# A recommendation tower on one core: ring fills moved between one-hot units, and the last tile's layers run in two halves of 64 rows

## The chip, the cores and the metric

The kernel runs on one core of a Trainium2 chip. The metric is device time in microseconds (us). Before the change three runs took 115.43 us at the median (112.62 to 117.65). The trace is of one profiled execution, which took 114.22 us.

## The reference

```python
e = stack([tbl_f[ids[:, f]] for f in range(26)], axis=1)   # (512, 26, 128), float32
x = concatenate([dense[:, None, :], e], axis=1)            # 27 slots of 128 per batch row
inter = einsum('bfd,bgd->bfg', x, x)                       # 27 x 27 products per batch row
z = concatenate([dense, inter[:, iu, ju]], axis=1)         # the 351 pairs above the diagonal
h = concatenate([z, dense], axis=1)                        # 607 columns
h = relu(h @ W_top1 + b_top1)                              # 512
h = relu(h @ W_top2 + b_top2)                              # 256
y = h @ W_top3                                             # (512, 1)
```

512 batch rows, 26 embedding tables (one of 125000 rows, nine of 12500, the rest of 1250 or 1000), all float32.

## The kernel before

The batch is four tiles of 128 rows. Each engine has one program, written by hand; semaphores order them.

**Embeddings, transposed.** Everything that the pair products read lies in `xt` with the feature dimension on the partitions. Nine tables of 1000 rows are not gathered but multiplied: VectorE makes one-hot matrices (L519), and TensorE multiplies them with the table, split in a high part that ScalarE makes (L361, L364) and a low part that VectorE makes (L502). A *unit* is one such table (units 0 to 2) or two (units 3 to 5); it has 8 steps. Unit 3 fills banks 2 and 3 of `xps`, unit 4 the two banks of `gps`, unit 5 (tables 7 and 8) bank 2 of `xps` for tiles 0 and 1, and its *rest* (8 steps, each a stage of its own later) bank 3 for tiles 2 and 3. Sixteen tables are gathered by GpSimd in 64 chunks (L341) into a ring of 32, and four chunks are a *group*: four transposes on TensorE (L660), then one copy by ScalarE (L373). Group g belongs to tile g // 4. One more table (`single`) and the dense features are transposed too (L655, L650). Units 0 to 2, single, dense and the groups take banks 0 and 1 of `xps` in turn: a fill waits until ScalarE has copied out the fill that had the bank before. ScalarE copies in the order of the fills, and makes the high parts of a unit's tables ahead of the copy of the unit before it.

**Pair products and layers.** A *part* (t, g) is 32 small matmuls (L683, 64 records in the trace) for 8 of the 32 columns of each quadrant of 32 batch rows; it needs group g of tile t in `xt`, copied. After four parts comes *z*: VectorE transposes the products (L535, three instructions), and VectorE (L540, L544) and ScalarE (L440, two) put the pairs together. *pairs* are three transposes on TensorE (L700) and a copy of the result (L550 or L411). *hidden1* (t, n) is one matmul with the dense features (L721) and three with the pairs (L725), for 128 of the 512 outputs; *hidden2* (t, n) four matmuls (L747); *output* two (L755). Each has a copy with bias and relu behind it (VectorE L564, ScalarE L425), and `mps` has one bank for each of the two engines, used in turn. A float32 matmul that isn't a transpose has two records in the trace. For the last tile, the first layer is cut differently: `last dense` goes ahead (L731), and each of three chunks of pairs is multiplied as it comes (L737).

**The order** is two lists that all engines walk through: `FIRST_ITEMS` (fills up to unit 5) and `STAGES` (all behind it). They set what stands next to what on each engine.

Of the kernel before, what the change touches and what calls it, by code (L numbers as in the profile page):

```python
# [6 lines left out]
P = 128  # L7
# [30 lines left out]
def slot_of(n):  # L38
# [28 lines left out]
STAGES = [("rest", 0), ("rest", 1), ("part", 0, 0), ("rest", 2), ("part", 0, 1), ("rest", 3), ("rest", 4), ("part", 0, 2),  # L67
          ("rest", 5), ("rest", 6), ("part", 0, 3), ("z", 0), ("rest", 7), ("group", 6), ("group", 7),
# [4 lines left out]
          ("part", 2, 2), ("hidden1", 1, 3), ("hidden2", 1, 0), ("group", 11), ("hidden2", 1, 1), ("part", 2, 3), ("z", 2),  # L73
          ("output", 1), ("group", 12), ("pairs", 2), ("hidden1", 2, 0), ("part", 3, 0), ("hidden1", 2, 1),
          ("hidden1", 2, 2), ("hidden1", 2, 3), ("group", 13), ("hidden2", 2, 0), ("part", 3, 1), ("hidden2", 2, 1),
          ("group", 14), ("output", 2), ("part", 3, 2), ("last dense", 3), ("last group", 15), ("part", 3, 3), ("z", 3),
          ("last pairs 0", 3), ("last pairs 1", 3), ("last pairs 2", 3),
          ("last hidden1 0", 3), ("last hidden1 1", 3), ("last hidden1 2", 3),
          ("hidden2", 3, 0), ("hidden2", 3, 1), ("output", 3)]
# [6 lines left out]
for what, g, *_ in STAGES:  # L86
# [29 lines left out]
def build(nc, dense, gather_ids, onehot_ids, tables, single_table, sixteen_tables, w_dense, w_pairs, b1, w2, b2, w3, out):  # L116
# [6 lines left out]
    with ExitStack() as ctx:  # L123
# [46 lines left out]


# [34 lines left out]
        def products(t):  # L206
            return xps[:, 2:4] if t % 2 else gps

# [46 lines left out]
        mlp_items = [("pairs", stage[1]) if stage[0] == "last pairs 0" else stage for stage in STAGES  # L255
# [13 lines left out]
        def hidden1_copied(t, n):  # L269

            if t == TILES - 1:
# [4 lines left out]
        def last_hidden(n):  # L276
            return gps[:, n % 2, n // 2 * P:(n // 2 + 1) * P]

        @block.sync
        def _(sp):  # L280
# [33 lines left out]
            sp.wait_ge(*copied(filled("output", TILES - 1) - 1))  # L314
# [31 lines left out]
        def _(act):  # L346
# [19 lines left out]
            def copy_xps(i):  # L366
# [15 lines left out]
                else:  # L382
                    nc.scalar.copy(dense_t[:], home[:, 0].rearrange("d (t b) -> d t b", b=P))
# [24 lines left out]
            def pairs_out(t):  # L408
                if bank_of("pairs", t) == ACT_BANK:
                    act.wait_ge(mps_filled, filled("pairs", t))  # L410
                    nc.scalar.copy(pairs_t[:], mps[0:CHUNK, ACT_BANK, 0:K_CHUNKS * P].rearrange(  # L411
                        "p (c b) -> p c b", b=P)).then_inc(mps_act, 1)

            def last_pairs_out(t, c):
                if c == 0 and bank_of("pairs", t) == ACT_BANK:
                    act.wait_ge(mps_filled, filled("pairs", t))
                    nc.scalar.copy(pairs_t[:, c, :], mps[0:CHUNK, ACT_BANK, 0:P]).then_inc(mps_act, 1)
                elif c == 1:
                    act.wait_ge(last_pairs_filled, 1)
                    nc.scalar.copy(pairs_t[:, c, :], xps[0:CHUNK, 0, 0:P]).then_inc(last_pairs_act, 1)  # L420

            def hidden_out(name, r, n, h, bias):
                if bank_of(name, r, n) == ACT_BANK:
                    act.wait_ge(mps_filled, filled(name, r, n))
                    nc.scalar.activation(h[:, n, 0:P], mps[:, ACT_BANK, 0:P], ACT.Relu,  # L425
                                         bias=bias[:, n:n + 1]).then_inc(mps_act, 1)

            def last_hidden1_out(t):
                for n in range(1, N1, 2):
                    act.wait_ge(last_filled, 2)  # L430
                    nc.scalar.activation(h1[:, n, 0:P], last_hidden(n), ACT.Relu, bias=b1_sb[:, n:n + 1]).then_inc(last_act, 1)
# [10 lines left out]
            def output_out(r):  # L442
                if bank_of("output", r) == ACT_BANK:
                    act.wait_ge(mps_filled, filled("output", r))
                    nc.scalar.copy(y[:, r * P:(r + 1) * P], mps[0:1, ACT_BANK, 0:P]).then_inc(mps_act, 1)

            act.wait_ge(biases_loaded, 48)
            for stage, t, *n in STAGES:
# [6 lines left out]
                elif stage == f"last hidden1 {K_CHUNKS - 1}":  # L455
                    last_hidden1_out(t)
                elif stage == "pairs":
                    pairs_out(t)
                elif stage in LAST_PAIRS:
                    last_pairs_out(t, LAST_PAIRS[stage])  # L460
# [8 lines left out]
        def _(dve):  # L469
# [36 lines left out]
            for u, unit in enumerate(UNITS):  # L506
# [5 lines left out]
                width = len(unit) * BATCH  # L512
                for k in range(ROWS_PER_PART):
# [5 lines left out]
                    nc.vector.tensor_scalar(onehot[:, step % ONEHOT_RING, 0:width], ids_of(u), row_id[:, k:k + 1],  # L519
# [7 lines left out]
            def interactions(t):  # L527
# [4 lines left out]
                blocks = products(t)[:, :, 0:Q_PER_BANK * N_SLOTS].rearrange("p h (q j) -> p j h q", j=N_SLOTS)  # L532
# [14 lines left out]
            def pairs_out(t):  # L547
                if bank_of("pairs", t) == DVE_BANK:
                    dve.wait_ge(mps_filled, filled("pairs", t))
                    nc.vector.tensor_copy(pairs_t[:], mps[0:CHUNK, DVE_BANK, 0:K_CHUNKS * P].rearrange(  # L550
                        "p (c b) -> p c b", b=P)).then_inc(mps_dve, 1)

            def last_pairs_out(t, c):
                if c == 0 and bank_of("pairs", t) == DVE_BANK:
                    dve.wait_ge(mps_filled, filled("pairs", t))
# [264 lines left out]
```

## Time and profile before

| | |
|---|---|
| median of three runs | 115.43 us (112.62 to 117.65) |
| profiled execution | 114.22 us |
| its span, first to last instruction | 112.5 us |
| TensorE busy | 90.9 us, 81% of the span |
| VectorE, ScalarE, GpSimd busy | 52.7, 44.8, 70.9 us |
| mean granted TensorE clock | 0.970 |

The trace's times count from the start of the span. A timeline row merges like instructions that follow each other: start, duration, engine, line, what is written and read, how many records, and in brackets how long the engine had stood idle before and what ended that. A matmul's duration includes the time until its result has landed, so rows overlap, and the next item's start tells when an item was through. The program has four stretches: to 24 us tables arrive and units 0 to 2 are made; to 53 units 3 to 5; to 102 parts, z and layers of tiles 0 to 2; then tile 3's layers, to 110.9.

### The profile page before, as it was taken

To read this page: it belongs to the slowest core of one execution; us is meant where nothing else is said; L and a number is where in the kernel's file an instruction comes from. 1 tells how busy PE (TensorE), PEld (TensorE's weight loads), DVE (VectorE), ACT (ScalarE), POOL (GpSimd) and SP (SyncE) were. 2 spreads that over 40 slices of the span, in tenths; PEclk is the share of its full clock that TensorE was granted. 3 is DMA by queue.
4 is the path that set the end of the run, shared out by engine and by line. 5 is a ranking of instruction groups with operands and counts; after the bars stand their busy time and mean duration, and the time that the engine had idled before them with its cause. 6 is when DMAs were issued, how large, how long until landed. Compare 5 with 4: busy or idle time off the path is not lost.

```text
span 112.5 us, 3385 instructions
## 1 busy us (share of the span) xinstructions
PE 90.9 (81%) x1492; PEld 76.6 (68%) x1492; DVE 52.7 (47%) x106; ACT 44.8 (40%) x78; POOL 70.9 (63%) x78
## 2 busy tenths in 40 slices
PE   0019998947999399799998589999996799983892
PEld 0017775726787388599987479978894699772880
DVE  4068898969989558960006015321017201106221
ACT  5049186689463894532006012331334003322030
POOL 5777787777777777877776777677767770000000
PEclk9999999998599999999999999999999859999999
DMA  0399999999999995111222121213212220000000
GB/s 12 90 303 242 274 262 290 224 235 225 233 227 249 235 224 155 50 47 47 70 58 54 48 74 53 48 47 73 55 47 52 63 54 23 6 6 0 0 6 1
DMA packets 5503, 12.54 MB, mean 112 GB/s; under 512 B 2014, under 2 KB 2142, under 8 KB 5488
## 3 DMA queue, kind: packets, MB, share of 16 engines
q1 hardware_dynamic: 3312, 7.86, 27.9%
q0 software_dynamic: 2176, 4.46, 16.2%
q8 instruction: 12, 0.20, 0.8%
q14 instruction: 3, 0.02, 0.1%
HBM read 12.31 MB, written 0.00 MB: 109 GB/s over the span
## 4 chain that ended last, share of the span: by engine, by line
PE 45%; DMA 16%; issue 12%; ACT 12%; DVE 11%; SPq 2%; ACTq 0%; DVEq 0%
DMA table<-tbl 15%; PE mps L725 8%; PE mps L747 7%; PE xps L683 6%; PE xps L631 4%; PE xps L630 4%; PE xps L660 4%; DVE onehot L519 4%; PE mps L721 3%; PE gps L683 3%; ACT mps L364 3%; DVE table_lo L502 3%; ACT table_hi L361 2%; ACT xt L378 2%; PE gps L737 2%
## 5 line engine op out<-in xcount | busy, mean ns | idle before, releaser
L341 POOL DMA_INDIRECT rows<-sixteen_tables,row_of x64 | 65.3, 1020 | 19.5 <-issue 18.9
L519 DVE TENSOR_SCALAR onehot<-ids_sb,row_id 125x512 fp32r<-125x512 int16 (+1 forms) x48 | 26.7, 619 | 4.9 <-DMA ids_sb<-onehot_ids 3.2
L606 PE MATMUL xps<-onehot,table_hi 125*128 125x512 f32 x24 | 9.0, 502 | 8.3 <-ACT table_hi L353 7.9
L630 PE MATMUL xps<-onehot,table_hi 125*128 125x256 f32 (+1 forms) x48 | 15.7, 351 | 0.0
L631 PE MATMUL xps<-onehot,table_lo 125*128 125x256 f32 (+1 forms) x48 | 15.1, 338 | 0.0
L564 DVE TENSOR_SCALAR h<-mps,b_sb 128x128 f32<-128x128 f32 x10 | 3.5, 351 | 24.0 <-PE mps L725 15.3
L373 ACT COPY xt<-xps 128x512 f32<-128x512 f32 (+2 forms) x17 | 9.4, 576 | 10.4 <-PE xps L660 10.3
L660 PE MATMUL xps<-ident,rows 128*128 128x128 f32 x64 | 9.6, 277 | 4.9 <-ACT xt L378 2.3
L606 PEld LDWEIGHTS xps<-onehot,table_hi 125*128 125x128 f32 x24 | 5.5, 233 | 10.7 <-issue 8.7
L725 PE MATMUL mps<-pairs_t,wp 117*128 117x128 f32 x72 | 11.1, 294 | 0.9 <-DVE pairs_t L550 0.9
L660 PEld LDWEIGHTS xps<-ident,rows 128*128 128x128 f32 x64 | 7.2, 141 | 6.0 <-ACT xt L378 2.5
L502 DVE TENSOR_TENSOR table_lo<-table,mps 125x1024 fp32r<-125x1024 f32 (+1 forms) x9 | 9.4, 1039 | 3.3 <-ACT mps L364 3.3
L725 PEld LDWEIGHTS mps<-pairs_t,wp 117*128 117x128 f32 x72 | 9.9, 208 | 1.2 <-DVE pairs_t L550 1.2
L630 PEld LDWEIGHTS xps<-onehot,table_hi 125*128 125x128 f32 x48 | 9.7, 201 | 1.0
L631 PEld LDWEIGHTS xps<-onehot,table_lo 125*128 125x128 f32 x48 | 9.7, 202 | 0.8
L425 ACT ACTIVATE h<-mps,b_sb 128x128 f32<-128x128 f32 x10 | 3.7, 368 | 16.0 <-PE mps L725 12.1
L378 ACT COPY xt<-xps 128x512 f32<-128x512 f32 (+1 forms) x6 | 5.8, 965 | 9.6 <-PE xps L631 5.9
L361 ACT CAST table_hi<-table 125x1024 fp32r<-125x1024 f32 (+1 forms) x9 | 8.2, 913 | 3.2 <-DMA table<-tbl 3.0
L683 PE MATMUL xps<-xt 128*27 128x27 f32 x512 | 6.8, 197 | 2.3 <-issue 1.1
L747 PE MATMUL mps<-h,w_sb 128*128 128x128 f32 x64 | 8.5, 280 | 0.1
L683 PEld LDWEIGHTS xps<-xt 128*27 128x27 f32 x512 | 5.6, 109 | 4.1 <-issue 1.6
L364 ACT CAST mps<-table 125x1024 fp32r<-125x1024 f32 (+1 forms) x9 | 7.9, 874 | 0.4 <-DVE table_lo L502 0.3
(68 smaller groups left out, 112.7 us busy)
## 6 DMA issues: line engine op xcount, KB each, us to landing
table<-tbl SPq DMA_DIRECT2D x6, 480.0 KB
table<-tbl SPq DMA_DIRECT2D x6, 240.0 KB
rows<-sixteen_tables,row_of POOLq DMA_INDIRECT x64, 5.9
ids_sb<-onehot_ids SPq DMA_DIRECT2D x1, 768.0 KB, 11.8
wp<-w_pairs SPq DMA_DIRECT2D x1, 702.0 KB
wd<-w_dense SPq DMA_DIRECT2D x1, 512.0 KB, 12.8
w_sb<-w SPq DMA_DIRECT2D x1, 512.0 KB
ids_sb<-onehot_ids SPq DMA_DIRECT2D x1, 256.0 KB, 6.3
```

The lines of the kernel that those rows point to most:

```text
L341: nc.gpsimd.indirect_dma_start(rows[:, c % ROWS_RING, :], None, sixteen_tables, bass.IndirectOffsetOnAxis(ap=row_of[:, c:c + 1], axis=0),) ...
L361: nc.scalar.copy(table_hi[:, n % SPLIT_RING, first:], table[:, n % TABLE_RING, first:]).then_inc(hi_ready, 1)
L364: nc.scalar.copy(high[:, first * DIM:].bitcast(f32r), table[:, n % TABLE_RING, first:]).then_inc(high_ready, 1)
L502: nc.vector.tensor_tensor(table_lo[:, n % SPLIT_RING, first:], table[:, n % TABLE_RING, first:], high[:, first * DIM:].rearrange("p (k d) ...
L519: nc.vector.tensor_scalar(onehot[:, step % ONEHOT_RING, 0:width], ids_of(u), row_id[:, k:k + 1], None, ALU.is_equal).then_inc(onehot_dve, 1)
L606: nc.tensor.matmul(home[:, 0], table_hi[:, u, k, :], onehot[:, step % ONEHOT_RING, 0:BATCH], start=(k == 0), stop=False)
L630: nc.tensor.matmul(o, table_hi[:, r, k, :], ids, start=(k == 0 and (x == 0 or u < LAST_UNIT)), stop=False)
L631: last = nc.tensor.matmul(o, table_lo[:, r, k, :], ids, start=False, stop=(k == ROWS_PER_PART - 1 and (x > 0 or u < LAST_UNIT)))
L660: last = nc.tensor.transpose(home[:, 0, x * P:(x + 1) * P], rows[:, (item[1] + x) % ROWS_RING, :], ident[:])
L683: last = nc.tensor.matmul(products(t)[s * Q:s * Q + N_SLOTS, q // Q_PER_BANK, c:c + N_SLOTS], x, x, start=True, stop=True)
L725: last = nc.tensor.matmul(o, wp[:, c, cols], pairs_t[:, c, :], start=False, stop=(c == K_CHUNKS - 1))
L747: last = nc.tensor.matmul(o, w2_sb[:, k, n * P:(n + 1) * P], h1[:, k, 0:P], start=(k == 0), stop=(k == N1 - 1))
```

## The change

`FIRST_ITEMS`: group 0 goes behind unit 3, groups 1 and 2 go behind unit 4, and groups 3 to 5 go out of the list, into `STAGES` among the rest steps. ScalarE's copy of the dense features is now three instructions.

`STAGES`: the products of tile 3 are taken in two halves. The first two parts fill one bank of products and the last two the other, and each bank holds 16 of the 32 rows of each quadrant, 64 batch rows in all. So there are five *passes*: 0 to 2 for whole tiles, 3 and 4 for the halves. z (3) and z (4) transpose a full set, one bank read twice; pairs, too, are transposed in full, and 64 of the 128 columns are copied, in three copies for pass 3 and one for each chunk in pass 4. All matmuls of the layers in passes 3 and 4 have 64 columns. Besides, group 11, part (2,3) and z (2) now stand ahead of hidden2 of tile 1, and each of parts (3,0) to (3,2) right behind its group.

```diff
-FIRST_ITEMS = [("unit", 0), ("unit", 1), ("unit", 2), ("single",), ("group", 0, 1), ("unit", 3), ("dense",),
-               ("group", 1, 1), ("group", 2, 1), ("unit", 4), ("group", 3, 1), ("group", 4, 1), ("group", 5, 1), ("unit", 5)]
+FIRST_ITEMS = [("unit", 0), ("unit", 1), ("unit", 2), ("single",), ("unit", 3), ("group", 0, 1), ("dense",), ("unit", 4),
+               ("group", 1, 1), ("group", 2, 1), ("unit", 5)]
...
+PASSES = TILES + 1
+LAST_PASS = PASSES - 1
...
-STAGES = [("rest", 0), ("rest", 1), ("part", 0, 0), ("rest", 2), ("part", 0, 1), ("rest", 3), ("rest", 4), ("part", 0, 2),
...
+          ("hidden1", 2, 2), ("hidden1", 2, 3), ("group", 13), ("part", 3, 1), ("z", 3), ("hidden2", 2, 0), ("hidden2", 2, 1),
+          ("output", 2), ("last dense",), ("pairs", 3), ("hidden1", 3, 0), ("hidden1", 3, 1), ("hidden1", 3, 2),
+          ("hidden1", 3, 3), ("group", 14), ("part", 3, 2), ("hidden2", 3, 0), ("hidden2", 3, 1), ("output", 3),
...
+        def width(v):
+            return P if v < TILES - 1 else P // 2
...
+        def rows_in(v, columns):
+            if v < TILES - 1:
+                return columns
+            half = v - (TILES - 1)
+            return columns.rearrange("p (s h q) -> p h s q", s=QUADS, h=2)[:, half]
...
                 else:
-                    nc.scalar.copy(dense_t[:], home[:, 0].rearrange("d (t b) -> d t b", b=P))
+                    whole = TILES - 1
+                    nc.scalar.copy(dense_t[:, 0:whole, :], home[:, 0, 0:whole * P].rearrange("d (t b) -> d t b", b=P))
+                    nc.scalar.copy(dense_t[:, whole, :].rearrange("d (h s q) -> d h s q", h=2, s=QUADS),
+                                   home[:, 0, whole * P:].rearrange("d (s h q) -> d h s q", s=QUADS, h=2))
...
+                        for c in range(K_CHUNKS):
+                            last = nc.vector.tensor_copy(quadrants(v, pairs_t[:, c, 0:width(v)]),
+                                                         rows_in(v, mps[0:CHUNK, DVE_BANK, c * P:(c + 1) * P]))
+                        last.then_inc(mps_dve, 1)
...
+                    half = t - (TILES - 1)
+                    blocks = products(tile_of(t))[:, half:half + 1, 0:Q_PER_BANK * N_SLOTS].rearrange(
+                        "p h (q j) -> p j h q", j=N_SLOTS).to_broadcast([P, N_SLOTS, 2, Q_PER_BANK])
...
-                if g == GROUPS_PER_TILE - 1:
+                if g == GROUPS_PER_TILE - 1 or (t, g) == (TILES - 1, GROUPS_PER_TILE // 2 - 1):
                     last.then_inc(gps_filled, 1)
...
-                    last = nc.tensor.matmul(o, wp[:, c, cols], pairs_t[:, c, :], start=False, stop=(c == K_CHUNKS - 1))
+                    last = nc.tensor.matmul(o, wp[:, c, cols], pairs_t[:, c, 0:width(t)], start=False, stop=(c == K_CHUNKS - 1))
```

TensorE between unit 3 and unit 4, before (the last step of unit 3, dense, groups 1 and 2, the first of unit 4):

```order
L630 MATMUL xps<-onehot,table_hi 128x512
L631 MATMUL xps<-onehot,table_lo 128x512
L650 MATMUL xps<-ident,dense_sb 128x128 x4
L660 MATMUL xps<-ident,rows 128x128 x8
L630 MATMUL gps<-onehot,table_hi 128x512
```

and in the changed kernel:

```order
L682 MATMUL xps<-onehot,table_hi 128x512
L683 MATMUL xps<-onehot,table_lo 128x512
L712 MATMUL xps<-ident,rows 128x128 x4
L702 MATMUL xps<-ident,dense_sb 128x128 x4
L682 MATMUL gps<-onehot,table_hi 128x512
```

Two groups behind dense have become one ahead of it.

TensorE before, from the output of tile 2 to the end (L683 is a part, L731 last dense, L737 last hidden1):

```order
L755 MATMUL mps<-h,w_sb 1x128 x2
L683 MATMUL xps<-xt 27x27 x32
L731 MATMUL gps<-dense_t,wd_sum 128x128 x4
L660 MATMUL xps<-ident,rows 128x128 x4
L683 MATMUL xps<-xt 27x27 x32
L700 MATMUL mps<-ident,pairs 117x128
L700 MATMUL xps<-ident,pairs 117x128 x2
L737 MATMUL gps<-pairs_t,wp 128x128 x12
L747 MATMUL mps<-h,w_sb 128x128 x8
L755 MATMUL mps<-h,w_sb 1x128 x2
```

In the changed kernel, between last dense and the last group (L735 is a part, L752 pairs, L777 and L781 hidden1, L803 hidden2, L811 the output):

```order
L787 MATMUL gps<-dense_t,wd_sum 128x64 x4
L752 MATMUL mps<-ident,pairs 117x128 x3
L777 MATMUL mps<-dense_t,wd_sum 128x64
L781 MATMUL mps<-pairs_t,wp 128x64 x3
...
L712 MATMUL xps<-ident,rows 128x128 x4
L735 MATMUL xps<-xt 27x27 x32
L803 MATMUL mps<-h,w_sb 128x64 x8
L811 MATMUL mps<-h,w_sb 1x64 x2
L712 MATMUL xps<-ident,rows 128x128 x4
L735 MATMUL xps<-xt 27x27 x32
```

The rows left out are three more hidden1 items. A whole set of layers has come in between, with 64 columns; what follows (pairs, L793, hidden2, output) is as before but 64 wide.

## Rows read from the trace of the kernel before

**Rows 1.** The page, busy time and its share of the span.

```profile
PE 90.9 (81%) x1492; PEld 76.6 (68%) x1492; DVE 52.7 (47%) x106; ACT 44.8 (40%) x78; POOL 70.9 (63%) x78
```

**Rows 2.** TensorE's timeline, 25 to 54 us: start, duration, line, what, idle before.

```profile
25.95 0.66 PE L660 MATMUL xps<-ident,rows 128*128 128x128 f32 x4 [2.26 <-ACT xt L378]
26.37 0.48 PE L630 MATMUL xps<-onehot,table_hi 125*128 125x512 f32 x1
...
35.38 0.60 PE L650 MATMUL xps<-ident,dense_sb 128*128 128x128 f32 x4
...
38.24 0.66 PE L660 MATMUL xps<-ident,rows 128*128 128x128 f32 x4 [1.82 <-ACT xt L384]
38.66 0.48 PE L630 MATMUL gps<-onehot,table_hi 125*128 125x512 f32 x1
...
46.02 1.04 PE L660 MATMUL xps<-ident,rows 128*128 128x128 f32 x8
...
53.25 0.85 PE L683 MATMUL gps<-xt 128*27 128x27 f32 x64
```

**Rows 3.** Timelines of VectorE and ScalarE, 24 to 49 us.

```profile
24.90 1.22 DVE L502 TENSOR_TENSOR table_lo<-table,mps 125x1024 fp32r<-125x1024 f32 x1 [0.90 <-ACT mps L364]
...
43.73 1.22 DVE L502 TENSOR_TENSOR table_lo<-table,mps 125x1024 fp32r<-125x1024 f32 x1 [0.42 <-ACT mps L364]
44.87 4.06 DVE L519 TENSOR_SCALAR onehot<-ids_sb,row_id 125x1024 fp32r<-125x1024 int16 x6
...
39.42 1.05 ACT L361 CAST table_hi<-table 125x1024 fp32r<-125x1024 f32 x1
```

**Rows 4.** TensorE's timeline, 71 to 74 us: hidden2, a group, pairs, output.

```profile
71.22 1.95 PE L747 MATMUL mps<-h,w_sb 128*128 128x128 f32 x16
73.01 0.60 PE L660 MATMUL xps<-ident,rows 128*128 128x128 f32 x4
73.44 0.49 PE L700 MATMUL mps<-ident,pairs 128*117 128x128 f32 x3
73.86 0.60 PE L755 MATMUL mps<-h,w_sb 128*1 128x128 f32 x4
```

**Rows 5.** TensorE's timeline, 84 to 102 us.

```profile
84.20 0.74 PE L683 MATMUL gps<-xt 128*27 128x27 f32 x64
...
85.33 0.66 PE L660 MATMUL xps<-ident,rows 128*128 128x128 f32 x4
...
87.39 0.46 PE L700 MATMUL mps<-ident,pairs 128*117 128x128 f32 x2 [0.78 <-DVE pairs L544]
...
88.50 1.34 PE L725 MATMUL mps<-pairs_t,wp 117*128 117x128 f32 x6 [0.43 <-DVE pairs_t L550]
...
98.57 0.74 PE L683 MATMUL xps<-xt 128*27 128x27 f32 x64
...
100.24 0.60 PE L660 MATMUL xps<-ident,rows 128*128 128x128 f32 x4
101.46 0.74 PE L683 MATMUL xps<-xt 128*27 128x27 f32 x64 [0.63 <-ACT xt L373]
```

**Rows 6.** VectorE's timeline: the end of z (2), and a bias step of the tail.

```profile
86.86 0.38 DVE L544 COPY_PREDICATED pairs<-mask,z 128x169 f32<-128x169 int32 x1
...
109.83 0.35 DVE L564 TENSOR_SCALAR h<-mps,b_sb 128x128 f32<-128x128 f32 x1 [2.12 <-PE mps L747]
```

**Rows 7.** Weight loads by shape: line, shape, how many, busy us, mean ns.

```profile
L747 PEld LDWEIGHTS mps<-h,w_sb 128*128 128x128 f32 x64 | 7.7, 191 | 0.4 <-issue 0.3
...
L683 PEld LDWEIGHTS gps<-xt 128*27 128x27 f32 x512 | 5.5, 104 | 1.2
...
L755 PEld LDWEIGHTS mps<-h,w_sb 128*1 128x1 f32 x16 | 0.9, 81 | 1.1 <-DVE h L564 0.4 <-issue 0.2
```

**Rows 8.** TensorE by stretch: stretch, length, busy (records), granted clock, DMA, GB/s.

```profile
88.90:92.20 3.30, 3.30 (x76) 0.50 0.16 41
...
102.30:105.70 3.40, 1.68 (x13) 1.00 0.00 0
```

More of the change, by code:

```diff
@@ L72 @@
           ("hidden1", 1, 0), ("part", 2, 0), ("hidden1", 1, 1), ("part", 2, 1), ("group", 10), ("hidden1", 1, 2),
[L73 to L79, printed above, removed]
+          ("part", 2, 2), ("hidden1", 1, 3), ("group", 11), ("part", 2, 3), ("z", 2), ("hidden2", 1, 0), ("hidden2", 1, 1),
+          ("output", 1), ("group", 12), ("part", 3, 0), ("pairs", 2), ("hidden1", 2, 0), ("hidden1", 2, 1),
+          ("hidden1", 2, 2), ("hidden1", 2, 3), ("group", 13), ("part", 3, 1), ("z", 3), ("hidden2", 2, 0), ("hidden2", 2, 1),
+          ("output", 2), ("last dense",), ("pairs", 3), ("hidden1", 3, 0), ("hidden1", 3, 1), ("hidden1", 3, 2),
+          ("hidden1", 3, 3), ("group", 14), ("part", 3, 2), ("hidden2", 3, 0), ("hidden2", 3, 1), ("output", 3),
+          ("last group", 15), ("part", 3, 3), ("z", 4),
+          ("last pairs 0",), ("last pairs 1",), ("last pairs 2",), ("last hidden1 0",), ("last hidden1 1",),
+          ("last hidden1 2",), ("hidden2", 4, 0), ("hidden2", 4, 1), ("output", 4)]
 LAST_PAIRS = {f"last pairs {c}": c for c in range(3)}
@@ L85 @@
 XPS_ITEMS = [(i[0], i[1] * CHUNKS_PER_GROUP, CHUNKS_PER_GROUP) if i[0] == "group" else i for i in FIRST_ITEMS]
-for what, g, *_ in STAGES:
+for what, g, *_ in [stage for stage in STAGES if len(stage) > 1]:
     if what == "group":
@@ L253, in unit_of @@
             return next(u for u, unit in enumerate(UNITS) if n in unit)
-        mlp_items = [("pairs", stage[1]) if stage[0] == "last pairs 0" else stage for stage in STAGES
+        mlp_items = [("pairs", LAST_PASS) if stage[0] == "last pairs 0" else stage for stage in STAGES
                      if stage[0] in ("pairs", "last pairs 0", "hidden1", "hidden2", "output")]
@@ L312, in _ @@
             sp.dma_start(w2_sb[:], w2).then_inc(weights_loaded, 16)
-            sp.wait_ge(*copied(filled("output", TILES - 1) - 1))
+            sp.wait_ge(*copied(filled("output", LAST_PASS) - 1))
             sp.dma_start(out.rearrange("b o -> o b"), y).then_inc(stored, 16)
@@ L444, in output_out @@
                     act.wait_ge(mps_filled, filled("output", r))
[L445 removed]
+                    nc.scalar.copy(rows_in(r, y_of(r)), quadrants(r, mps[0:1, ACT_BANK, 0:width(r)])).then_inc(mps_act, 1)
             act.wait_ge(biases_loaded, 48)
[L448 removed]
+            for stage, *n in STAGES:
+                t, n = n[0] if n else None, n[1:]
                 if stage == "group" or (stage, t) == ("rest", ROWS_PER_PART - 1):
@@ L754, in output @@
                     pe.wait_ge(*copied(mlp_items.index(("hidden2", r, k))))
-                    last = nc.tensor.matmul(bank[0:1, 0:P], w3_sb[:, k:k + 1], h2[:, k, 0:P],
+                    last = nc.tensor.matmul(bank[0:1, 0:width(r)], w3_sb[:, k:k + 1], h2[:, k, 0:width(r)],
                                             start=(k == 0), stop=(k == N2 - 1))
                 last.then_inc(mps_filled, 1)
-            for stage, t, *n in STAGES:
+            for stage, *n in STAGES:
+                t, n = n[0] if n else None, n[1:]
                 if stage == "group":
```

134 lines of the change are left out of this document (80 added, 54 removed).

## Prediction

> **What bounds the kernel now.** I read the page's busy times first: TensorE is busy for 81% of the span, no other engine above 63% [rows 1]. Up to 24 us the table transfers hold everything back, and the change touches nothing there. From 24 us on I read TensorE's timeline for its holes. In the first part holes stand in front of ring fills: a fill needs the bank that the fill two places earlier used, and ScalarE must have copied that bank out. The fills at 25.95 and 38.24 waited so, the second for the copies of the dense features [rows 2]. The last part, from the end of the first layer of tile 1 to the last output, is a chain through three engines: TensorE multiplies, VectorE or ScalarE copies, TensorE goes on [rows 5, 6]. There what counts is how many TensorE items there are, and how often an item stands right behind the copy that it needs.
>
> **First items: a gain of 2.3.** Unit 3 no longer has group 0's transposes ahead of it; it now waits for VectorE's low part of table 4, which ends at 24.90 + 1.22 = 26.12 [rows 3]. So it begins at 26.15 in place of 26.37, and ends at 35.2 (35.38 before). Group 0 and dense (0.44 each) have free banks, so unit 4 starts at 36.05, not 38.66 [rows 2]. It takes 46.02 - 38.66 = 7.36, to 43.4; groups 1 and 2 bring that to 44.3. Unit 5 then stands against the split of tables 7 and 8, which doesn't move as far: ScalarE now does the unit's copy, group 0 and three dense copies before it, in place of two dense copies and two groups, and I put its first cast at 38.6 instead of 39.42, so the last low part ends at 44.1 instead of 44.95. Six more one-hot steps of VectorE, 0.68 each, follow (44.87 to 48.9 before [rows 3]), now ending at 48.1, and the last step's four matmuls end unit 5 at 48.6. Group 3 (0.44) and two rest steps (0.96) put the first interaction part of tile 0 at 50.1 against 53.25 [rows 2]: 3.15 earlier. Groups 4 and 5, done by then before, still cost 0.88. Net 2.3. No transfer is issued in another order. The later fills release gathers later; GpSimd has a ring of 32 chunks before it needs group 0's release, so I let nothing come of it. Bounds: nothing, if ScalarE's casts or VectorE's steps come no earlier; 3.2, if the two groups hid in unit 5's waits.
>
> **New instructions: a loss of 6.2.** The last tile's layers are issued twice. Added are 3 transposes (one set of 0.42, from 73.44 to 73.86 [rows 4]), 16 matmuls of the first layer, 8 of the second and 2 of the output. A 128-column float32 matmul is two records, and 16 records of the second layer took 73.01 - 71.22 = 1.79 [rows 4], 0.22 for an instruction. Does one of 64 columns cost less? TensorE's timeline has none. The bounds are 0.22 (no saving) and 0.11 (half the columns, half the time). What decides is the weight load, which is as wide as before: a load of one column took 81 ns, of 27 columns 104, of 128 columns 191 [rows 7]. That is 0.87 ns a column over a fixed part, so a full load occupies its path for about 110 ns, just the 112 ns spacing of the records. There is a load for every record, so the loads alone keep the spacing. I take 0.22: 26 x 0.22 + 0.42 = 6.1, with the gaps 6.2.
>
> The Trainium skill, "TensorE: Matmul & The Clock Gate", section "LDWEIGHTS (loading the stationary operand)", has a load last its columns over 1.2 GHz, 107 ns for 128; the slope of the three loads agrees. By that rule the sum stays as it is. The same page's section "Back-to-back issue gap" gives a matmul of up to 64 moving columns some 60 cycles against 134 for 128, which speaks for the first rival below.
>
> **Where the items now stand: a loss of 2.2.** (a) Groups 11 to 14 are now followed at once by the interaction part that reads them. Group 15 was so before: fill at 100.24, 0.44 long, part at 101.46, so 0.78 of waiting for ScalarE's copy [rows 5]. Four more are 3.1; less the 0.4 that part (3,2) waited before: +2.7. The lower bound is that 0.4 each, +1.2. (b) Second layer and output now follow a z stage at once. VectorE is done with z 2.37 after the part's end (84.87 to 87.24 [rows 5, 6]), and only then does the second layer's bias step of 0.35 run, while TensorE has 1.79 of matmuls. 2.37 + 0.35 - 1.79, less the output's first matmul of 0.2 that needn't wait, leaves a hole of 0.8; there are two such, and one of 0.3 without a z: +1.9. Before, the part and group 14 covered them. (c) In return pairs (2) no longer waits for its z. From 85.77 to 88.50 TensorE had 0.64 of work, a hole of 2.1 [rows 5]; now only the copies of the pairs are in the way, 0.6 and 0.7 (three narrow copies for the first half): -0.8. (d) Behind that hole the granted clock was at 0.50, the 1.2 GHz level, for 3.3 us [rows 8], and items took twice as long. With the long hole gone I let it stay high: -1.6. The two-piece order adds only short holes, none as long. The extra z stage of VectorE (2 us) lies beside matmuls except as counted in (b).
>
> **The end.** From the last part's start the chain is the same, with 64 columns. Its matmuls keep their time by the above; three bias steps and copies get some 0.07 shorter: -0.2.
>
> **Sum.** -2.3 + 6.2 + 2.7 + 1.9 - 0.8 - 1.6 - 0.2 = +5.9. The profiled execution took 114.22 (span 112.5), so 120.1; the median of the three runs is 1.2 above it, which would give 121.3. I forecast 120.5. The runs spread from 112.62 to 117.65, and 2% of the median is 2.3 us, about the least that this kernel's measurement can tell from no change.
>
> **Rivals.**
> 1. *Half the columns, half the time* (the one that isn't slower). The 52 instructions of 64 columns (26 new, 26 that were of 128) would each be 0.11 shorter, 5.5 with those that lie in waits left out: 5.9 - 5.5 = +0.4, or 114.6 to 115.9. It decides once an instruction costs under about 0.155 (below that the rest is within 2%). For it: the moving stream really halves. Against it: the load's slope [rows 7], and each record brings its own load. Chance 0.10.
> 2. *The clock falls again in the second half.* TensorE now has many holes of 0.6 to 0.8 there. If they are enough, each stretch at 1.2 GHz costs what the one at 88.9 cost, about 1.65, or up to twice that: 122.2 to 123.8. For it: TensorE is some quarter idle there. Against: from 102.3 to 105.7 it was busy for only 1.68 of 3.4 us, and the chain behind stayed at 2.4 GHz [rows 8]. Chance 0.22.
> 3. *The start gains nothing*, as unit 5 waits for VectorE's steps and the tables as long as before: 120.5 + 2.3 = 122.8. Against it: ScalarE has less ahead of the casts, and VectorE stood idle before the last two splits. Chance 0.10.
> 4. *The waits are shorter than priced*, a group's copy as for part (3,2), and the holes before the outputs half of mine: -1.5 -1.0, so 118.0. Chance 0.13.
>
> **How the numbers follow.** The forecast itself has 0.45. The range leaves out most of rival 1 and the worst of rivals 2 and 3 together: 115.6 to 124.6, which also holds the 1.2 between the profiled execution and the median. Slower by over 2% is over 117.7: the forecast, rivals 2 and 3, and about half of rival 4, 0.83. Within 2%: most of rival 1 and the rest of 4, 0.13. Faster by over 2% would need rival 1 with a slow stretch less at the start too: 0.04.
>
> **What would show it.** Right: unit 4 beginning at about 36 and the first part of tile 0 at about 50; records of 64-column matmuls spaced at 0.11; a wait of 0.7 to 0.8 before parts (2,3), (3,0), (3,1), (3,2); 8 to 9 us more between the first layer of tile 1 and the last part; the stretch from there to the last output at 8.6 to 8.8. Wrong: the last 12 first-layer matmuls in 1.3 to 2.0 rather than 2.7 (rival 1), granted clock 0.50 in the second half (rival 2), unit 5 ending after 51 (rival 3).

## The result: 10% slower, not 5%

| | before | after |
|---|---|---|
| median | 114.59 us (4 runs, 112.62 to 117.65) | 124.95 us (4 runs, 124.36 to 127.7) |
| ratio | | 1.102, 95% interval 1.087 to 1.117 |
| profiled execution | 114.22 us, span 112.5 | 124.83 us, span 123.1 |
| mean granted clock of it | 0.970 | 0.936 |

The forecast was 120.5 us, with 124.6 as the upper end; the time lies above the range. The direction was right, the size wrong: 10.6 us more span where 5.9 were worked out. Medians are of all runs, while a ratio and its interval compare the fast runs alone, those within 1.5% of their kernel's fastest (two of the four before, three of the four after). The granted clock of TensorE falls in some executions where in others it doesn't, and the time of one kernel differs by 3 us and more with it, so below each run's mean clock stands beside its span.

The page after, with busy times and the clock by slices (its last line; a slice is 3.1 us):

```profile
PE 100.0 (81%) x1547; PEld 84.9 (69%) x1547; DVE 55.2 (45%) x117; ACT 46.4 (38%) x85; POOL 69.4 (56%) x78
...
PEclk9999999999999999999977999999999999995555
```

TensorE has 55 records more and 9.1 us more of busy time [rows 1], and the clock is at half for the last four slices. The timeline of TensorE after, first the places that answer to [rows 2] (the start of unit 3, its end, groups 1 and 2, the first part of tile 1):

```profile
27.21 0.50 PE L682 MATMUL xps<-onehot,table_hi 125*128 125x512 f32 x1 [3.35 <-DVE table_lo L538]
...
34.61 0.60 PE L712 MATMUL xps<-ident,rows 128*128 128x128 f32 x4
...
42.84 1.04 PE L712 MATMUL xps<-ident,rows 128*128 128x128 f32 x8
...
58.22 1.50 PE L735 MATMUL xps<-xt 128*27 128x27 f32 x126 [0.17 <-ACT xt L403]
```

Unit 4 ends at 42.84 instead of 46.02, and tile 0's first part stands at 49.56 instead of 53.25. Tile 1's first part, at 58.22 here, and the end of hidden1 (1,3) were at these places before:

```profile
61.06 1.79 PE L683 MATMUL xps<-xt 128*27 128x27 f32 x126 [0.29 <-ACT xt L378]
...
81.84 1.10 PE L747 MATMUL mps<-h,w_sb 128*128 128x128 f32 x8
```

Not all of this is the new order. Unit 3 itself took 9.0 us before (26.37 to 35.38) and 7.4 after (27.21 to 34.61), with the same matmuls. The clock was at 0.50 in the one and at 1.00 in the other; first the kernel before, then the changed one:

```profile
27.50:30.80 3.30, 3.30 (x10) 0.50 1.03 231
27.50:30.80 3.30, 3.30 (x16) 1.00 1.02 231
```

Then what answers to [rows 5]: groups with their parts, the new layers, and the end.

```profile
80.39 0.60 PE L712 MATMUL xps<-ident,rows 128*128 128x128 f32 x4
81.67 0.92 PE L735 MATMUL gps<-xt 128*27 128x27 f32 x64 [0.68 <-ACT xt L398]
...
99.95 0.83 PE L781 MATMUL mps<-pairs_t,wp 117*128 117x64 f32 x6
100.62 0.39 PE L777 MATMUL mps<-dense_t,wd_sum 128*128 128x64 f32 x2
...
108.22 0.74 PE L735 MATMUL xps<-xt 128*27 128x27 f32 x64 [0.63 <-ACT xt L398]
110.02 0.34 PE L752 MATMUL mps<-ident,pairs 128*117 128x128 f32 x1 [1.06 <-ACT pairs L475]
111.12 0.75 PE L752 MATMUL xps<-ident,pairs 128*117 128x128 f32 x2 [0.76 <-DVE pairs L586]
111.66 5.22 PE L793 MATMUL gps<-pairs_t,wp 117*128 117x64 f32 x24
116.67 3.86 PE L803 MATMUL mps<-h,w_sb 128*128 128x64 f32 x16
120.46 0.82 PE L811 MATMUL mps<-h,w_sb 128*1 128x64 f32 x4
```

Every part right behind its group waits 0.63 to 0.68 for ScalarE's copy. Six records of 64 columns lie between 99.95 and 100.62, 0.11 each, as with 128 columns. But the last 24 records of the first layer took 5.0 and the 16 of the second 3.8, where e3_fill, below, takes 2.8 and 2.1 for them at full clock. TensorE by stretch shows why (length, busy, records, granted clock, share of DMA, GB/s):

```profile
107.90:111.20 3.30, 1.16 (x66) 0.94 0.02 5
111.30:114.70 3.40, 3.40 (x17) 0.50 0.00 0
114.70:118.10 3.40, 3.40 (x17) 0.50 0.00 0
```

The clock fell to 0.50, the 1.2 GHz level, after TensorE had been busy for 1.16 of 3.30 us, and it didn't come back before the end though TensorE then ran without a hole to 118.1. After 88.9 in the kernel before it had come back [rows 8].

Where the 10.6 us are, by the starts of the same items in both traces: group 11, behind hidden1 (1,3), begins at 80.39, and the same point (the end of hidden1 (1,3)) was at 81.84 before: -1.45. From there to the last part 27.83 against 19.62: +8.2. From the last part's start to the end of the span 14.88 against 11.04: +3.8.

### The profile page after: what moved, and what is told of

It reads as the page before. It is cut to its first block, busy times and chain, and to the rows that moved or that the text cites. A ratio compares the mean times of both kernels' runs of the same rounds, so it can differ in the third digit from the quotient of the medians.

```text
span 123.1 us, 3521 instructions
## 1 busy us (share of the span) xinstructions
PE 100.0 (81%) x1547; PEld 84.9 (69%) x1547; DVE 55.2 (45%) x117; ACT 46.4 (38%) x85; POOL 69.4 (56%) x78
## 3 DMA queue, kind: packets, MB, share of 16 engines
q0 software_dynamic: 2176, 4.46, 14.9%
## 4 chain that ended last, share of the span: by engine, by line
PE 62%; DMA 16%; DVE 8%; ACT 6%; issue 4%; SPq 1%; DVEq 0%
DMA table<-tbl 14%; PE mps L781 10%; PE xps L682 7%; PE mps L803 6%; PE xps L683 6%; PE xps L735 6%; PE xps L712 5%; PE gps L735 5%; PE gps L793 4%; PE mps L777 3%; PE gps L682 3%; PE gps L683 3%; ACT xt L398 3%; DVE z L577 3%; DVE table_lo L538 2%
## 5 line engine op out<-in xcount | busy, mean ns | idle before, releaser
L366 POOL DMA_INDIRECT rows<-sixteen_tables,row_of x64 | 63.8, 997 | 19.5 <-issue 18.9
L615 DVE TENSOR_SCALAR h<-mps,b_sb 128x128 f32<-128x128 f32 (+1 forms) x13 | 4.3, 330 | 27.3 <-PE mps L781 17.9
L781 PE MATMUL mps<-pairs_t,wp 117*128 117x128 f32 (+1 forms) x96 | 14.4, 289 | 1.3 <-DVE pairs_t L593 0.9
L683 PE MATMUL xps<-onehot,table_lo 125*128 125x256 f32 (+1 forms) x48 | 14.3, 318 | 0.0
L781 PEld LDWEIGHTS mps<-pairs_t,wp 117*128 117x128 f32 x96 | 12.8, 203 | 1.8 <-DVE pairs_t L593 1.2
L658 PEld LDWEIGHTS xps<-onehot,table_hi 125*128 125x128 f32 x24 | 5.1, 218 | 11.8 <-issue 9.9
L682 PEld LDWEIGHTS xps<-onehot,table_hi 125*128 125x128 f32 x48 | 9.1, 189 | 4.7 <-DVE table_lo L538 3.6
L803 PE MATMUL mps<-h,w_sb 128*128 128x128 f32 (+1 forms) x80 | 11.9, 308 | 0.0
L460 ACT ACTIVATE h<-mps,b_sb 128x128 f32<-128x128 f32 (+1 forms) x13 | 4.6, 351 | 18.4 <-PE mps L781 14.8
L803 PEld LDWEIGHTS mps<-h,w_sb 128*128 128x128 f32 x80 | 11.1, 220 | 0.3 <-ACT h L466 0.2
L735 PE MATMUL xps<-xt 128*27 128x27 f32 x512 | 6.9, 197 | 4.2 <-ACT xt L398 2.7
L735 PEld LDWEIGHTS xps<-xt 128*27 128x27 f32 x512 | 5.8, 109 | 6.1 <-ACT xt L398 3.6
L683 PEld LDWEIGHTS xps<-onehot,table_lo 125*128 125x128 f32 x48 | 9.1, 190 | 0.6
```

Of the source, the lines that this page charges most:

```text
L366: nc.gpsimd.indirect_dma_start(rows[:, c % ROWS_RING, :], None, sixteen_tables, bass.IndirectOffsetOnAxis(ap=row_of[:, c:c + 1], axis=0),) ...
L658: nc.tensor.matmul(home[:, 0], table_hi[:, u, k, :], onehot[:, step % ONEHOT_RING, 0:BATCH], start=(k == 0), stop=False)
L682: nc.tensor.matmul(o, table_hi[:, r, k, :], ids, start=(k == 0 and (x == 0 or u < LAST_UNIT)), stop=False)
L683: last = nc.tensor.matmul(o, table_lo[:, r, k, :], ids, start=False, stop=(k == ROWS_PER_PART - 1 and (x > 0 or u < LAST_UNIT)))
L735: last = nc.tensor.matmul(products(t)[s * Q:s * Q + N_SLOTS, q // Q_PER_BANK, c:c + N_SLOTS], x, x, start=True, stop=True)
L781: last = nc.tensor.matmul(o, wp[:, c, cols], pairs_t[:, c, 0:width(t)], start=False, stop=(c == K_CHUNKS - 1))
```

## The experiments

Two theories for the last 3.8 us. **N**: a matmul of 64 columns lasts as long as one of 128, for its weight load, but does not bring the clock back once it is low. **H**: the holes made the clock fall, and that it stayed low has nothing to do with the width. Besides, the other two terms were taken apart: the first items, and the order against the new instructions.

### e1_first: the new first items alone

```diff
--- the kernel before
+FIRST_ITEMS = [("unit", 0), ("unit", 1), ("unit", 2), ("single",), ("unit", 3), ("group", 0, 1), ("dense",), ("unit", 4),
+               ("group", 1, 1), ("group", 2, 1), ("unit", 5)]
...
+STAGES = [("group", 3), ("rest", 0), ("rest", 1), ("part", 0, 0), ("rest", 2), ("part", 0, 1), ("group", 4), ("rest", 3),
+          ("rest", 4), ("part", 0, 2), ("rest", 5), ("group", 5), ("rest", 6), ("part", 0, 3), ("z", 0), ("rest", 7),
```

> The kernel before with the new first items alone (groups 3 to 5 among the rest steps), no halves. Unit 4 begins at about 35.5 and tile 1's first part is issued 2.8 us earlier than before, as in the changed kernel's trace (58.22 against 61.06). Whatever theory of the tail holds, the rest of the program is as before, so the time falls by 2.3 to 2.8 us, give or take one stretch of the clock at 1.2 GHz (1.7): 110 to 113.

Measured: 110.87 us at the median (107.98 to 111.95, 4 runs) against 114.74 for the kernel before on the same chip (112.67 to 120.73, 7 runs). Its spans were 106.2 at clock 1.0, 109.1 and 109.2 at 0.984, 110.2 at 0.969; the kernel before had 110.9 to 113.0 at 0.985. At the same clock, 0.984 and 0.985, that is a gain of 2 to 4 us for the first items by themselves, and the halves have to answer for more than the whole change costs.

### e2_wide: the halves on 128 columns

```diff
--- the changed kernel
-            return P if v < TILES - 1 else P // 2
+            return P
...
-                            last = nc.vector.tensor_copy(quadrants(v, pairs_t[:, c, 0:width(v)]),
-                                                         rows_in(v, mps[0:CHUNK, DVE_BANK, c * P:(c + 1) * P]))
+                            last = nc.vector.tensor_copy(pairs_t[:, c, :],
+                                                         mps[0:CHUNK, DVE_BANK, c * P:(c + 1) * P])
```

> The changed kernel with all matmuls of passes 3 and 4 on 128 columns again (both halves of the columns are copied, multiplied and biased, the half that counts is stored); order and number of instructions are the changed kernel's. Theory N (narrow matmuls keep the clock low): at full clock nothing gets slower, because weight loads set the spacing, and once the clock falls before the tail it comes back after one stretch of some 3.4 us, so the span from the last part to the end is 11 to 13 us instead of 14.9, and the total 2 to 4 us less than the changed kernel. Theory H (the holes alone): the clock stays at 0.5 to the end all the same, 14.9, and the total is the changed kernel's or more. If columns set the time: slower than the changed kernel by some 5.

Measured: 122.2 us at the median (118.69 to 123.96, 4 runs), 2.7 less than the changed kernel, with twice the columns in its last two passes. Its clocks were 0.986, 0.958, 0.958 and 1.0; the changed kernel's were 0.936, 0.922, 0.902 and 0.933. The changed kernel wasn't run again beside it, and the kernel before had medians of 114.59, 114.74 and 116.48 in three rounds, so 2.7 alone isn't much; the traces say more. In the profiled run the clock stayed up in the tail, so it doesn't show a recovery; it shows the layers' time at full clock:

```profile
112.42 2.84 PE L791 MATMUL gps<-pairs_t,wp 117*128 117x128 f32 x24
115.36 2.20 PE L801 MATMUL mps<-h,w_sb 128*128 128x128 f32 x16
```

At clock 1.0 its span was 117.0, against 116.8 for the next kernel, with 64 columns, at the same clock. What follows: the number of columns, 64 or 128, hardly changes the time at full clock (2.8 and 2.9 us for the 24 records). Whether the width kept the clock down in the changed kernel's tail isn't shown by this run.

### e3_fill: fillers in the two waits for z (4)

```diff
--- the changed kernel
+            def fill(times):
+                for _ in range(times):
+                    nc.tensor.matmul(xps[:, 0, 256:256 + P], ident[:], ident[:], start=True, stop=True)
             def last_pairs(c):
+                fill((4, 3, 0)[c])
```

> The changed kernel with 7 filler matmuls of 128 columns (four ahead of last pairs 0, three ahead of last pairs 1, 0.22 us each at full clock) in the two waits of TensorE for z (4). Theory H: with the holes filled the clock doesn't fall ahead of the tail, and the tail takes 11.1 instead of 14.9; total 3 to 4 less. Theory N: the fall comes at the next stretch, because the 64-column matmuls count too little, so the tail gains only what lies in the stretch that stays high (about 1.7), total 1 to 2 less.

Measured: 118.82 us at the median (118.59 to 120.06, 4 runs), 6.1 less than the changed kernel. The tail of its trace, from the last part on (L798 is the last hidden1, L808 hidden2):

```profile
106.37 0.74 PE L735 MATMUL xps<-xt 128*27 128x27 f32 x64 [0.63 <-ACT xt L398]
...
109.57 2.79 PE L798 MATMUL gps<-pairs_t,wp 117*128 117x64 f32 x24
112.38 2.16 PE L808 MATMUL mps<-h,w_sb 128*128 128x64 f32 x16
```

The layers are at full clock: 24 records in 2.8 us, just what 128 columns take in e2_wide. From the last part to the end are 10.6 us instead of 14.9. The other 1.8 of the 6.1 lies ahead of group 11 (78.60 against 80.39), where nothing was changed: the two executions had their falls of the clock at other places, at 27 here and at 63 there. The hole is thus what lets the clock fall in the tail. Theory H's number for the tail came out, and theory N was wrong on its own terms in the gain: the clock did not fall again during 5 us of narrow matmuls. What keeps it down once it is down is the next question.

### e4_narrow_tail: the kernel before, last tile's layers on 64 columns

```diff
--- the kernel before
-            return gps[:, n % 2, n // 2 * P:(n // 2 + 1) * P]
+            return gps[:, n % 2, n // 2 * P:n // 2 * P + P // 2]
...
-                    last = nc.tensor.matmul(last_hidden(n), wp[:, c, n * P:(n + 1) * P], pairs_t[:, c, :],
+                    last = nc.tensor.matmul(last_hidden(n), wp[:, c, n * P:(n + 1) * P], pairs_t[:, c, 0:P // 2],
```

and the same in last dense, hidden2, output and their copies.

> The kernel before with the layers of the last tile (last dense to the output) on 64 columns; 64 of the 128 rows of the last tile aren't computed. Nothing else is changed. Theory N: matmuls keep their spacing of 0.11 us a record at full clock, no gain; the clock falls in the tail in most runs and stays low, so 2 to 4 us slower than before. Theory H: the holes are those of the kernel before, the clock stays high, and the time is before's less 0.2. If columns set the time: 2.5 us faster.

Measured: 116.66 us at the median (112.89 to 116.94, 4 runs; clocks 0.922, 0.931, 0.932, 0.963) against 114.74 (clocks 0.928 to 0.985, 7 runs). The medians alone don't settle it; the trace does. Stretches before, during and after the last first-layer matmuls (busy us by engine, then clock):

```profile
100.40:103.30 2.90, 1.08 (x65) 0.81 (x65) 1.97 (x6) 0.56 (x3) 0.00 (x0) 1.00 0.00 0
103.70:108.50 4.80, 4.80 (x26) 4.80 (x25) 0.70 (x3) 0.21 (x1) 0.00 (x0) 0.51 0.00 0
108.60:112.30 3.70, 3.70 (x17) 3.48 (x16) 0.00 (x0) 0.83 (x3) 0.00 (x0) 0.50 0.02 4
```

Same holes as in the kernel before, half the columns, and the clock is at 0.50 for the whole of the layers. (The mean of 0.922 holds another fall, from 63 to 70 us, behind pairs (0) and ahead of layers of 128 columns.) Columns setting the time is out.

### e5_order: the order, without the halves

```diff
--- e1_first
-          ("part", 2, 2), ("hidden1", 1, 3), ("hidden2", 1, 0), ("group", 11), ("hidden2", 1, 1), ("part", 2, 3), ("z", 2),
-          ("output", 1), ("group", 12), ("pairs", 2), ("hidden1", 2, 0), ("part", 3, 0), ("hidden1", 2, 1),
-          ("hidden1", 2, 2), ("hidden1", 2, 3), ("group", 13), ("hidden2", 2, 0), ("part", 3, 1), ("hidden2", 2, 1),
-          ("group", 14), ("output", 2), ("part", 3, 2), ("last dense", 3), ("last group", 15), ("part", 3, 3), ("z", 3),
+          ("part", 2, 2), ("hidden1", 1, 3), ("group", 11), ("part", 2, 3), ("z", 2), ("hidden2", 1, 0), ("hidden2", 1, 1),
+          ("output", 1), ("group", 12), ("part", 3, 0), ("pairs", 2), ("hidden1", 2, 0), ("hidden1", 2, 1),
+          ("hidden1", 2, 2), ("hidden1", 2, 3), ("group", 13), ("part", 3, 1), ("hidden2", 2, 0), ("hidden2", 2, 1),
+          ("output", 2), ("group", 14), ("part", 3, 2), ("last dense", 3), ("last group", 15), ("part", 3, 3), ("z", 3),
```

> First items as in the change, tile 3 undivided, but groups 11 to 14, part (2,3), z (2) and the second layers of tiles 1 and 2 in the changed kernel's order. It separates what the order costs from what the 29 new instructions cost. From the steps of the prediction, at full clock: four more copies waited for, 0.78 each less 0.4 (+2.7), the holes before two outputs (+0.8 and +0.3), pairs (2) without its wait for z (-1.5): 2 to 2.5 slower than e1_first (span 106.2 at clock 1.0), so a span of 108.2 to 108.7 at full clock and 1.65 for each slow stretch. If the order were free and the instructions cost everything: 106.2.

Measured: 115.1 us at the median (112.27 to 119.51, 4 runs). The totals carry too many falls of the clock to compare, so I read the stretch from group 11 (behind hidden1 (1,3)) to the last part, here and, from the end of hidden1 (1,3) too, in e1_first. The clock was at 1.00 in both:

```profile
80.77 0.60 PE L661 MATMUL xps<-ident,rows 128*128 128x128 f32 x4
...
101.49 0.74 PE L684 MATMUL xps<-xt 128*27 128x27 f32 x64 [0.63 <-ACT xt L374]
```

```profile
76.78 1.10 PE L748 MATMUL mps<-h,w_sb 128*128 128x128 f32 x8
...
95.24 0.74 PE L684 MATMUL xps<-xt 128*27 128x27 f32 x64 [0.63 <-ACT xt L374]
```

20.7 us against 18.5. So the order costs 2.3, within the 2 to 2.5 that were expected. In the kernel before the stretch took 19.62, as the clock's fall at 88.9 lies in it. That fall cost 1.2: from the pairs' part of hidden1 (2,0) to that of hidden1 (2,2) the kernel before takes 3.9 (88.50 to 92.42) and e1_first 2.7 (83.37 to 86.09). It isn't the 1.65 of the expectation, since part (3,0) among these items, with its 27 columns, takes 0.90 at half clock and 0.86 in e1_first. The changed kernel takes 27.8 for the stretch, 7.1 more than e5_order: the 29 new instructions (6.2) and their waits (0.9).

### e6_apart: groups and parts apart, with the fillers

```diff
--- e3_fill
+          ("part", 2, 2), ("group", 11), ("hidden1", 1, 3), ("part", 2, 3), ("z", 2), ("hidden2", 1, 0), ("hidden2", 1, 1),
+          ("group", 12), ("output", 1), ("part", 3, 0), ("pairs", 2), ("hidden1", 2, 0), ("hidden1", 2, 1),
+          ("hidden1", 2, 2), ("group", 13), ("hidden1", 2, 3), ("part", 3, 1), ("z", 3), ("hidden2", 2, 0), ("hidden2", 2, 1),
+          ("last dense",), ("output", 2), ("pairs", 3), ("hidden1", 3, 0), ("hidden1", 3, 1), ("hidden1", 3, 2),
+          ("group", 14), ("hidden1", 3, 3), ("part", 3, 2), ("hidden2", 3, 0), ("hidden2", 3, 1),
+          ("last group", 15), ("output", 3), ("part", 3, 3), ("z", 4),
```

> The changed kernel with the 7 fillers of e3_fill, and with another item between each group and its part (group 11 ahead of hidden1 (1,3), 12 and 15 ahead of the output, 13 and 14 ahead of the last hidden1, last dense ahead of output (2)). If the waits for ScalarE's copy cost 0.68 to 0.78 each as read, these five and part of the holes before the outputs go: 3.5 to 4.5 less than e3_fill (span 116.8 at clock 1.0), so a span of 112.3 to 113.3. If the halves' cost is in the instructions alone, no change.

Measured: 115.7 us at the median (113.2 to 117.05, 10 runs), against 116.48 for the kernel before on this chip; ratio 1.002 (0.990 to 1.013). Its shortest span was 111.5, at clock 0.997; e3_fill had 116.8 at 1.0. From part (2,2) to the last part it takes 25.1 us (78.56 to 103.70) where e3_fill takes 29.7 (76.69 to 106.37): 4.5 less. So the waits cost what they read, and the halves in a good order, with fillers, only get back to the kernel before.

### e7_keep: the first items, and no long hole

```diff
--- e1_first
+                    for _ in range(8 if u == N_ALONE else 0):
+                        nc.tensor.matmul(home[:, 0, 0:P], ident[:], ident[:], start=True, stop=True)
                     pe.wait_ge(lo_ready, unit[-1] + 1)
...
+                    fill(bank[:, 384:512], (2, 4, 0)[c] if t == 2 else 0)
...
+                fill(xps[:, 0, 256:256 + P], (4, 3, 0)[c])
```

`fill` is that of e3_fill, with the place it writes to as its first argument.

> e1_first with fillers of 128 columns in TensorE's long waits: eight ahead of unit 3, six around the transposes of pairs (2), seven around those of the last tile. If the clock's falls come from those waits, the granted clock stays at 1.0 in every run and the time is that of e1_first's best run, 108, with little spread (median of e1_first 110.9); at least 5% faster than before. If the falls have another cause, the median stays at 110 to 111 and the spread too.

Measured: 108.83 us at the median (108.16 to 109.51, 6 runs) against 116.48 (113.18 to 119.57, 17 runs) on the same chip; ratio 0.953 (0.947 to 0.959). The clock was 1.0 in five runs and 0.999 in one. This beats both kernels; it computes what the kernel before computes, and adds only matmuls that nobody reads. The spread of the kernel before, 6.4 us, is gone with the clock's falls. Its slowest run, 109.51, is also faster than the fastest of e6_apart, 113.2 at clock 0.997, which has the same seven fillers in the tail and the halves: cutting the tile costs time at full clock too.

### e8_narrow_all: all layers on 64 columns

```diff
--- the kernel before (all tiles' copies, matmuls and bias steps alike)
-                    last = nc.tensor.matmul(o, wp[:, c, cols], pairs_t[:, c, :], start=False, stop=(c == K_CHUNKS - 1))
+                    last = nc.tensor.matmul(o, wp[:, c, cols], pairs_t[:, c, 0:P // 2], start=False, stop=(c == K_CHUNKS - 1))
```

> The kernel before with the layers of all four tiles on 64 columns (half of the batch rows aren't computed); same instructions, same order, same holes. Theory N (a narrow matmul lasts as long but counts for less with whatever grants the clock): the clock falls during the layers from 65 us on, where TensorE stands at no hole, and stays at 0.5 for much of the rest; mean clock 0.75 to 0.9 and 4 to 12 us slower than before. If width doesn't matter to the clock: before's time less up to 0.5. If columns set the time: 9 us faster.

Measured: 126.34 us at the median (121.45 to 129.8, 4 runs; clocks 0.786 to 0.875) against 116.48: 10 us slower with half of the layers' columns, and its fastest run is slower than the slowest of the kernel before's 17 (119.57). The page's clock by slices, and the stretches after the hole at pairs (2):

```profile
PEclk9999999975699999999999999999975555555555
```

```profile
92.40:99.00 6.60, 6.60 (x38) 0.50 0.10 25
99.00:106.00 7.00, 6.84 (x153) 0.50 0.02 5
106.00:113.00 7.00, 4.83 (x81) 0.50 0.00 0
113.00:120.00 7.00, 7.00 (x34) 0.50 0.01 2
```

The loss was as expected, the place was not. From 65 to 90 us narrow layers ran at full clock, with parts and groups between them; it fell behind the hole at pairs (2), at 91.3, and stayed down to the last matmul, 30 us later. Narrow matmuls don't pull the clock down here, they don't bring it back.

### e9_hole_wide and e10_hole_narrow: a forced fall, with 128 and with 64 columns

```diff
--- the kernel before (e9); e4_narrow_tail (e10)
+                for i in range(9 if t == TILES - 1 else 0):
+                    nc.vector.transpose(z[:, 0:ROWS_PER_CHUNK, :], blocks[:, 0:ROWS_PER_CHUNK]).then_inc(again, 1)
+                    dve.wait_ge(again, i + 1)
```

> The kernel before; VectorE repeats the first transpose of z (3) nine times, so TensorE stands for about 5 us ahead of the last tile's layers instead of 1.06, and the clock falls there for certain. The layers are on 128 columns. Theory N: it comes back within the layers, as in the trace of before after 88.9, where 128-column matmuls ran for 3.3 us at 0.50: the layers take 6.3 + at most 2.5, and the rest is at 1.0. Rival R (once fallen that late it stays down, whatever the width): 0.50 to the end, the layers take 11 to 12.

> e9_hole_wide with the last tile's layers on 64 columns (64 of its 128 rows aren't computed), nothing else. Theory N: the clock falls in the same hole and stays at 0.50 to the end, so the layers take 11 to 12 us and the kernel 3 to 5 more than e9_hole_wide though it multiplies half as many columns. Rival R: both alike.

Measured: e9 117.24 and 120.89 us, e10 121.56 and 125.02: 4.2 more in the mean for half the columns, from two runs each that differ by 3.5 among themselves. The tails of the two profiled executions are the cleaner measure. The timelines, e9 first:

```profile
108.37 0.53 PE L703 MATMUL mps<-ident,pairs 128*117 128x128 f32 x1 [5.71 <-ACT pairs L440]
...
110.01 4.17 PE L740 MATMUL gps<-pairs_t,wp 117*128 117x128 f32 x24
114.28 2.20 PE L750 MATMUL mps<-h,w_sb 128*128 128x128 f32 x16
116.40 0.89 PE L758 MATMUL mps<-h,w_sb 128*1 128x128 f32 x4
```

```profile
106.67 0.53 PE L707 MATMUL mps<-ident,pairs 128*117 128x128 f32 x1 [5.71 <-ACT pairs L441]
...
108.31 5.22 PE L744 MATMUL gps<-pairs_t,wp 117*128 117x64 f32 x24
113.33 3.86 PE L755 MATMUL mps<-h,w_sb 128*128 128x64 f32 x16
117.12 0.82 PE L764 MATMUL mps<-h,w_sb 128*1 128x64 f32 x4
```

Both stood for 5.71 us, both began the layers at 0.50. With 128 columns the clock was back within the first layer's 24 records, and the 16 of the second took their usual 2.2. With 64 they took 3.86: it never came back. From there the layers last 7.3 (110.01 to 117.3) and 9.6 (108.31 to 117.9), 2.3 more for half the columns; the 11 to 12 I expected for e10 was too much, as part of its tail is no matmul. Rival R is out, and with it H for the staying low; N holds in this form: holes make the clock fall, and 64-column matmuls don't raise it again.

This is one execution of each, but all twelve traces agree. Up to their last matmul the clock falls 15 times in them. Eleven times one-hot matmuls or layers of 128 columns came behind the fall, and it was back within 3.4 to 6.8 us. Four times layers of 64 columns came (the changed kernel, e4_narrow_tail, e8_narrow_all, e10_hole_narrow), and it stayed at 0.50 to the last matmul.

## Why the prediction was wrong

1. **First items: predicted 2.3, measured 2.8, and so near by luck** (tile 1's first part from 61.06 before to 58.22; tile 0's 3.7 earlier, less 0.9 for groups 4 and 5). Two things that the prediction didn't have nearly cancelled. It gave unit 3 9.05 us in the changed kernel (26.15 to 35.2), its length before. That length held a fall of the clock, at 0.50 from 27.5 to 30.8, which the prediction didn't see; the changed kernel's execution had none there, and 1.6 us came from that and not from the order. The other way, unit 3 began 1.06 later than forecast, at 27.21, because VectorE's low part of table 4 ended at 27.15 and not at 26.12. From unit 3's start to tile 1's first part it is 34.7 us before and 33.1 in e4_narrow_tail (25.80 to 58.91), which is the kernel before up to there and had no fall; it is 31.0 in the changed kernel and 30.9 in e1_first. So at full clock the new items save 2.1 to 2.2 there, and with the 0.2 by which unit 3 can begin sooner (26.14 in e1_first) the forecast's 2.3 stands for a like clock: 2.3 + 1.6 - 1.06 is the 2.8. Behind it another fall, at 63, took 1.4 of the 2.8 back, so 1.45 is left at group 11.
2. **New instructions: 6.2, confirmed.** 64-column records stand 0.11 apart in the changed kernel and in e3_fill, and e2_wide is as long as e3_fill at the same clock. The slope of the loads [rows 7], 0.87 ns a column, had said so. Rival 1 is out. The Trainium skill, "TensorE: Matmul & The Clock Gate", section "LDWEIGHTS (loading the stationary operand)", has a load last its columns over 1.2 GHz, which is 107 ns for 128 and agrees with the 0.11 us.
3. **Order: predicted 2.2, measured 2.0, from two terms that were both too large.** The forecast was 3.8 at full clock, less 1.6 for the clock. Together with step 2 it had 8.4 from hidden1 (1,3) to the last part; it is 8.2. At full clock the order and the waits of the new instructions cost 3.2 (2.3 by e5_order, and 0.9), and the fall at 88.9 had cost 1.2. Group-to-part waits were 0.78 by the sum and show as 0.68 of idle beside the switch. Step (d), that the clock doesn't fall behind pairs (2), held in this execution.
4. **The end: predicted -0.2, measured +3.8. This is the step that failed.** I took it that 64-column matmuls keep their time, which is true of their spacing at full clock, and drew from [rows 8] that the tail's holes are harmless, since the kernel before came through them at 2.4 GHz. Two things were missing. The same holes can cost the clock in one execution and not in another: the tail's two holes, 1.06 and 0.76, stand alike in the traces of the kernel before, e1_first, e5_order and e2_wide, where the clock came through, and in those of e4_narrow_tail and the changed kernel, where it fell. So one trace was no proof that they are harmless. And with 128 columns behind it a fall there is shorter (in e9_hole_wide the clock was back 2.7 us into the layers); after the change 64-column ones came, and it lasted to the end, in the profiled run 9.6 us at half speed. Rival 2 named the fall but priced it by the stretch at 88.9, where matmuls of 128 columns ended it, at 1.65 or twice that; it cost 3.6 here. The price of a fall isn't a constant; it depends on what runs next.

Had I put the tail's layers at 1.2 GHz, the sum would have been 5.9 + 4 = 9.9 against 10.6; of the rest, 0.85 is the start (1.45 gained up to group 11 where 2.3 were forecast), and -0.2 the middle.

The Trainium skill, "TensorE: Matmul & The Clock Gate", section "Why this matters for your kernels", has it that TensorE should be kept busy continuously to get past the lower clock. In the changed kernel's tail and in e8_narrow_all TensorE was busy for 3.40 of 3.40 and 7.00 of 7.00 us and stayed at 0.50, so busy time as the trace counts it was not enough; here the measurement decides.

What stays open: no width but 64 and 128 was run behind a fall, so which width still brings the clock back isn't known. Nor is it shown whether narrow layers also make a fall likelier. With the tail's own holes and no fillers the clock fell there in both traces that came to it at full clock with 64 columns (the changed kernel, e4_narrow_tail), and in none of the four with 128 (the kernel before, e1_first, e2_wide, e5_order); that is too few to tell. And why it falls in one execution and not in the next, at 27 and at 63 us as in the tail, isn't explained beyond the holes in front.

## What to carry to other kernels

Cutting a float32 matmul's moving columns from 128 to 64 saved nothing here, where each has its own full weight load, and each of the four falls of the clock ahead of such layers lasted to the last matmul; check what the narrow matmuls stand behind before you halve a tile to shorten a tail. Look at the granted clock under the durations that a sum is built from: a unit that takes 9.0 us in one trace and 7.4 in another with the same matmuls has a fall in it. Price a hole not only by its length but by what runs after it. A few matmuls that nobody reads, in the long waits, kept the clock up in all six runs of e7_keep, whose spread was 1.4 us where the kernel before's was 6.4, and its median 2 us below that of e1_first, which was run in other rounds.

## What the runs showed of the hardware

- After a fall, TensorE stayed at 1.2 GHz for 30 us of layers with 64 columns, parts and groups (e8_narrow_all, busy for 25.3 of the 27.6 us shown); with 128 columns it was back within the 24 records after the hole (e9_hole_wide).
- At full clock 64-column layers, with parts and groups between them, did not lose it: 25 us in e8_narrow_all, and the last 5 us of matmuls in e3_fill.
- Half as many columns made a kernel slower: 126.34 against 116.48 us.
- A hole's length doesn't say by itself whether the clock falls. Ahead of unit 3 TensorE was busy for 1.64 of 3.90 us in the kernel before and the clock fell; it was busy for 0.56 of the same 3.90 us in the changed kernel, with a hole of 3.35, and the clock stayed at 1.00.
